# A causal mask moved from TensorE to GpSimd for four of twelve score units per batch

**Trace summary.** One profiled execution on the slowest core, in us unless ns is written; L12 is line 12 of the kernel. 1 busy time (PEld: TensorE's weight loads), 2 busy tenths in 40 slices (PEclk: granted clock), 3 DMA queues, 4 the chain that ended last, 5 costly groups with the idle time before them and its releaser, 6 DMA issues.

```text
span 626.2 us, 19232 instructions
## 1 busy us (share of the span) xinstructions
PE 562.8 (90%) x5299; PEld 392.4 (63%) x5299; DVE 493.7 (79%) x2658; ACT 460.5 (74%) x1290; POOL 214.3 (34%) x432
## 2 busy tenths in 40 slices
PE   1556889999999999699999999699999999999964
PEld 1334556767767777467767777467767777776543
DVE  5567878988888898578888998488888898886241
ACT  1212678888888888488888888488888888877863
POOL 2111123334344444134344444134344444322242
PEclk9999999999999999899999999799999999999995
DMA  2388877766665665655675665656676665650000
GB/s 59 57 90 90 96 95 88 88 83 86 90 89 89 92 86 86 87 66 87 86 95 84 93 88 83 92 64 90 88 91 89 89 88 83 86 75 12 11 9 26
DMA packets 101987, 48.94 MB, mean 78 GB/s; under 512 B 10482, under 2 KB 101874, under 8 KB 101874
## 3 DMA queue, kind: packets, MB, share of 16 engines
q1 hardware_dynamic: 98706, 46.82, 55.9%
q10 hardware_dynamic: 3168, 0.79, 0.6%
HBM read 4.85 MB, written 4.19 MB: 14 GB/s over the span
## 4 chain that ended last, share of the span: by engine, by line
PE 83%; DMA 5%; issue 3%; SPq 3%; ACT 2%; DVE 2%; POOL 0%; POOLq 0%; DVEq 0%; ACTq 0%
PE sexp L771 22%; PE misc L771 20%; PE smax L771 16%; PE pvps L771 16%; DMA qs<-qsec 4%; PE misc L852 3%; SPq L334 2%; PE misc L876 2%; PE misc L889 1%; PE misc L890 1%; PE misc L860 1%; PE misc L826 1%; DMA rraw<-in_L_ffn_routers_dram 1%; SPq L315 1%; SPq L330 1%
## 5 line engine op out<-in xcount | busy, mean ns | idle before, releaser
L580 ACT ACTIVATE probs<-sexp 128x512 f32<-128x512 f32 x384 | 231.5, 607 | 46.3 <-PE sexp L771 45.9
L718 DVE CUSTOM_DVE_ANT_0 masked<-smax,mask 128x256 bf16<-128x256 f32 x512 | 193.8, 417 | 18.6 <-PE smax L771 15.3
L771 PE MATMUL smax<-kd,qs 96*128 96x128 bf16 (+1 forms) x1024 | 152.4, 253 | 1.1 <-DVE mx L718 0.9
L771 PE MATMUL sexp<-qs,kd 99*128 99x512 bf16 (+1 forms) x512 | 146.7, 327 | 0.0
L771 PE MATMUL sexp<-identb,mask 128*128 128x256 bf16 (+1 forms) x384 | 119.6, 312 | 1.9 <-ACT probs L580 1.9
L771 PE MATMUL pvps<-probs,vaug 128*32 128x256 f32 (+1 forms) x2048 | 110.2, 333 | 0.0
L771 PEld LDWEIGHTS smax<-kd,qs 96*128 96x128 bf16 x1024 | 87.7, 101 | 32.3 <-issue 7.9
L375 POOL TENSOR_TENSOR rstd<-vare,neghalf 128x2 f32<-128x2 f32 x128 | 91.9, 718 | 10.1 <-POOL vare L372 0.2
L771 PEld LDWEIGHTS pvps<-probs,vaug 128*32 128x32 f32 x2048 | 53.7, 109 | 55.9 <-issue 28.8
L372 POOL TENSOR_TENSOR vare<-msq,eps 128x2 f32<-128x2 f32 x64 | 12.5, 195 | 187.5 <-ACT square L451 187.5
L713 DVE CUSTOM_DVE_ANT_0 masked<-smax,mask 128x128 bf16<-128x128 f32 x256 | 58.9, 286 | 5.1 <-PE smax L771 2.8
(11 more groups left out here) (111 smaller groups left out, 1019.3 us busy)
## 6 DMA issues: line engine op xcount, KB each, us to landing
qs<-qsec SPq DMA_DIRECT2D x192, 128.0 KB, 5.1
kd<-parts SPq DMA_DIRECT2D x192, 64.0 KB, 3.1
xin<-in_L_attn_x_dram SPq DMA_DIRECT2D x32, 128.0 KB, 6.2
out_dram<-outb SPq DMA_DIRECT2D x32, 128.0 KB, 5.8
qs<-mrows ACTq DMA_DIRECT2D x32, 24.0 KB
wraw<-in_L_attn_w_qkv_dram SPq DMA_DIRECT2D x3, 64.0 KB
wraw<-n_L_ffn_leaf_values_dram SPq DMA_DIRECT2D x2, 64.0 KB
wraw<-in_L_attn_w_o_dram SPq DMA_DIRECT2D x1, 64.0 KB
```

What stands on the lines that cost most here:

```text
L580: nc.scalar.activation(probs[b.two][:, n, :], sexp[n % 2][:, :], ACT.Exp, scale=float(DK) ** -0.5).then_inc(exp_done, 1)
L718: last = nc.vector.tensor_tensor_reduce(masked2[:, kind - 1, ab, :], smax[n % 3][:, 256 * ab:256 * ab + 256], mask2[:, :, :].rearrange("p ...
L771: return nc.tensor.matmul(dst, lhsT, rhs, start=start, stop=stop, skip_group_check=True)
```

**Old kernel.**

| what | before |
|---|---|
| time, median of 3 runs | 628.95 us (626.93 to 629.02) |
| the profiled execution's own time | 628.14 us |
| its span in the trace | 626.2 us |
| busy: TensorE matmul / VectorE / ScalarE / GpSimd | 90% / 79% / 74% / 34% |
| chain that ended last, TensorE's share | 83% |
| mask matmuls in the second pass, all widths | 384, 119.6 us |

**Task.**

```python
def _L0_attn_ref(x, w_qkv, w_o):                    # 16 heads of 8
    qkv = jnp.einsum('bsm,qhkm->qbhsk', x, w_qkv)
    Q, K, V = (qkv[0], qkv[1], qkv[2])
    scores = jnp.einsum('bhsk,bhtk->bhst', Q, K) / jnp.sqrt(d_k)
    causal = jnp.tril(jnp.ones((seq_len, seq_len), dtype=bool))
    scores = jnp.where(causal, scores, -jnp.inf)
    probs = jax.nn.softmax(scores, axis=-1)
    attn = jnp.einsum('bhst,bhtk->bhsk', probs, V)
    attn_cat = jnp.transpose(attn, (0, 2, 1, 3)).reshape(b, s, h * k)
    return jnp.einsum('bsd,md->bsm', attn_cat, w_o)
...
    gate = jax.nn.sigmoid(q_flat @ routers.T)
    leaf_prob = _leaf_probs(gate)                   # products of 8 gates for 256 leaves
    ret = (leaf_prob @ leaf_values).reshape(Bv, Tv, d)
    return jnp.einsum('btd,ed->bte', ret, Wout_w) + Wout_b
...
x = x + _layernorm(_L0_attn_ref(_layernorm(x, axis=-1), L0_attn_w_qkv, L0_attn_w_o), axis=-1)
x = x + _layernorm(_L0_ffn_ref(_layernorm(x, axis=-1), ...), axis=-1)
```

**Patch.** In the third unit of each group the mask matmul is left out, and GpSimd sets the masked elements of `probs` to zero by one `affine_select` of 128 x 512 elements behind the exponential. These four jobs have the times 49, 52, 55 and 58, which are slots 1, 4, 7 and 10, and stand in GpSimd's program behind the scales of the first layer norm (`rstd_of(0)`, slot 4) and the subtraction (slot 3), and before the other jobs of their slot. The first and third parts of the product with V wait for two and four of these jobs in place of six and twelve exponentials.

```diff
+T_CAUSAL = 49
...
+            def causal(b, unit):
+
+                pool.wait_ge(exp_done, b.count(UNITS, unit + 1))
+                pool.nop(nofuse=True)
+                view = probs[b.two][:, unit, :].rearrange("p (h s) -> p h s", h=4)
+                nc.gpsimd.affine_select(out=view, in_=view, compare_op=ALU.is_ge, fill=0.0, base=0,
+                                        pattern=[[0, 4], [1, 128]], channel_multiplier=-1
+                                        ).then_inc(causal_done, 1)
+
...
+                    for g in range(4):
+                        b = st.batch(slot, T_CAUSAL + 3 * g)
+                        if b:
+                            causal(b, 3 * g + 2)
...
-                                causal_mask_turned(S[:, :].rearrange("p (h n) -> p h n", h=4), 4)
                                 for j in range(2):
                                     hp = 2 * g + j
                                     last = mm(S[:, 256 * j:256 * j + 256], K[0:STACK + MROWS, hp, 128:256],
-                                              Q[0:STACK + MROWS, hp, :, 128:256], False, True)
+                                              Q[0:STACK + MROWS, hp, :, 128:256], True, True)
...
                             if ab == 0:
-                                pe.wait_ge(exp_done, b.count(UNITS, 6 * half + 6))
+                                pe.wait_ge(causal_done, b.count(4, 2 * half + 2))
```

More of the change, by code:

```diff
@@ L268, in sandwich_kernel @@
         exp_done = sem("exp_done")
+        causal_done = sem("causal_done")
         pv_ps = sem("pv_ps")
```

**Predicted.** TensorE was taken to bound the kernel; 1.6 us delay less 0.44 us for masks gave about +1.1 us per step, less 0.4 us gave +0.7, times 31 some 21 us: 650 us forecast, range 633 to 668 us.

**Outcome.** The kernel now needs 8.1% more time.

The change made the kernel slower, by more than the range allowed: 678.42 us (675.13 to 682.02, 4 runs) against 627.94 us of the kernel before, a ratio of 1.0807 with a 95% interval of 1.0752 to 1.0863.

The account below looks back on a forecast made before the run.

Parts of the forecast that it names:

- the range: Whole kernel: forecast time of 650 us, with a range of 633 to 668 us.
- the select at 0.6 to 1.0 us: GpSimd: estimated time of one select of 512 columns, from 0.29 us for 128 x 128, part of it fixed.
- about 0.9 foretold: GpSimd's order: second select ends near 309.2, behind the first norm's scales, which end at 308.32.
- TensorE would wait about 1.6 us a step: First part of the product with V: waiting for the second select delays TensorE about 1.6 us each step.
- the net of a step: Per step: TensorE's delay less mask savings, about +1.1 us; less some 0.4 us for fewer waits, +0.7 us.
- 0.44 us for two masks: TensorE, slots 9 and 0: two omitted masks still save 0.44 us; those of slots 3 and 6 are swallowed.
- 0.4 us for fewer waits elsewhere: Rest of the step: a later TensorE meets fewer waits for VectorE and ScalarE, some 0.4 us taken off.
- +0.7 us: Per step: the net added time after both deductions, times 31, some 21 us.
- The gain: TensorE: four omitted masks of 0.22 us save 0.88 us per step, about 28 us over 32 batches.
- The other side: Norm's scales come early relative to TensorE, the wait vanishes, most of 28 us kept, near 604 us; chance of faster 0.13.

**Why the prediction had the direction and missed the size.**

**Main cause.** The first part of the product with V came to wait for GpSimd's second select, which GpSimd's program puts behind the scales of the first layer norm. GpSimd comes to these only after it has waited for VectorE's aggregate of the norm ahead of the tree and worked off that norm's scale, a sum and a subtraction; VectorE's step up to that aggregate begins with the gates of the tree; and TensorE makes the gates right behind that part of the product. So the new wait closed a loop: select, product with V, gates, VectorE's step, GpSimd's queue, select. Once round took 18.34 us in the changed kernel, where the step had been 16.69 us and TensorE had held 83% of the chain that ended last, and TensorE stood 52.9 us in all. With the product's first part moved one slot later, behind the gates, and everything else as in the change, the kernel took 606.71 us instead of 678.42, a ratio of 0.9684 (0.9655 to 0.9713) to the kernel before, and the wait fell to 5.5 us.

**What was right.** The prediction put the select at 0.6 to 1.0 us (0.638 us measured), said that it would end behind the scales (0.55 us behind them, 332.38 to 332.93, for about 0.9 foretold), and that TensorE would wait about 1.6 us a step (52.9 us in 29 recorded waits, 1.8 us each). The place in GpSimd's order, not its load of 43%, decides: with the second select alone put ahead of the scales the kernel took 626.51 us, the time of before.

**The step that failed: the net of a step.** From the 1.6 us the prediction took off 0.44 us for two masks, and 0.4 us for fewer waits elsewhere, and reached +0.7 us, 21 us in all, for a measured 50. It treated the step as TensorE's work plus one wait. Both deductions need TensorE to be the limit of the rest of the step, and it was not: VectorE stood waiting for the gates 79.3 us in all, 40.6 before, and then had no idle time in 10.4 us until the aggregate (335.92 to 346.28), nor GpSimd from there to the select. On such a path a TensorE that is done sooner gives nothing: with the masks put back on TensorE beside the selects the kernel took 660.34 us, 18 us less than with the masks out. And the net put two things at nothing, which the next paragraphs size: what VectorE loses beside GpSimd, and TensorE's clock behind the wait.

**Put at nothing: two engines at once.** In the changed kernel's step a tree operation of 128 x 256 took 0.96 us beside GpSimd's residual sum, 0.42 us in the kernel before, and one of 128 x 32 took 0.53 us beside a select, 0.19 us before. Both are operations with two inputs. The Trainium skill, "GPSIMD Engine Reference", section Specifications, says that GpSimd's SBUF interfaces are shared with VectorE, with contention for VectorE instructions that have two SBUF inputs or run in a 2-port mode; the traces agree, with 0.42 against 0.96 us. Both lie on the loop and make 0.88 us of its 18.34. With the masks back the larger one escaped the sum and took 0.42 us, the smaller took 0.63, and the step was 17.90 us. Without the extra time of the two operations the loop would be 17.46 us either way, an estimate from these rows, and 0.77 us above the step before. So the forecast's +0.7 us a step is near the cost of the wait alone, but by luck: the masks, which it took off, made no difference to the loop. With seven matmuls per batch put into the wait to keep TensorE busy the kernel took 671.19 us, 44 us above the kernel before, and the tree's operations with two inputs took 21 us more in all (111.6 for 90.6).

**Put at nothing: the clock.** After a wait of 2.36 us at 311.45 TensorE's granted clock fell to 1.2 GHz for about 3.4 us, and that step took 19.20 us; after a wait of 1.49 us in the next step it stayed at 2.4 GHz, and the step took 18.34 us. Over the run the granted clock was 0.939, 0.975 before. With the seven matmuls per batch, whose result is not used, in the wait it was 0.965, and the time 671.19 us for 678.42, so that the drops cost about 7 us. The Trainium skill, "TensorE: Matmul & The Clock Gate", section What's actually happening, says that "the default state is throttled, and activity releases the throttle"; the drop behind a wait of 2.36 us agrees.

**Why the masks made it faster.** Of the 18 us between 678.42 and 660.34 some 7 are the clock, and 11 are left between the kernel with the matmuls in its wait and the one with the masks back. In these two the 128 x 256 operation took over 0.5 us in 21 and in 2 of 32 steps, and the tree's operations with two inputs took 111.6 and 102.5 us in all. That accounts for 9 of the 11 us if all of it lies on the loop, which was not shown for every step. In the changed kernel itself the operation was that long in 13 steps.

**The gain was also too large.** The prediction took 0.22 us of TensorE for each mask, 28 us in all. With neither masks nor selects the kernel took 608.45 us, 19 us below the kernel before. Which engine takes back the other 9 us stays open.

**The other side.** The prediction named one way to be faster: the wait vanishes and the time is near 604 us. It did not come by itself; one slot more between the select and its reader brought it, at 606.71 us.

The sum, in runs: 33 us for the selects and the wait with the masks in place (660.34 against 627.24; the tree's operations with two inputs take 12 us longer in it), 11 us more when the masks go and TensorE is kept busy (671.19), 7 us more when it is not (678.42).

**What to carry to other kernels.**

When work moves to another engine, follow its new wait all the way round: from the engine that now waits, through what it feeds, back to what stands ahead of the moved work in the new engine's program. If that closes a ring and nothing else takes longer, its length is the step, and work saved on an engine that is not on the ring, or that waits in it, gives nothing. What two engines cost each other on the ring counts in full. Then look for the reader that can come later: here one slot of slack made 678 into 607 us.

**What the runs showed of the hardware.**

An operation of VectorE took more than twice its time beside one of GpSimd, and in the steps read here the one that started later paid: when GpSimd's residual sum began 0.05 us ahead, VectorE's tree operation of 128 x 256 took 0.96 us for 0.42; when VectorE's began 0.07 us ahead, the sum took 0.93 us for 0.72. And added TensorE work in a wait made a kernel faster: seven matmuls per batch more, 678.42 to 671.19 us, with the granted clock at 0.965 for 0.939.
